# One pair of states per group read out by VectorE in place of GpSimd in a selective-scan kernel

### What is the reference?

```python
dA = jnp.exp(dt_t[:, :, None] * A)                    # 1024 channels x 16 states
h = h * dA + (dt_t * u_t)[:, :, None] * B_t[:, None, :]
y = jnp.einsum('bdn,bn->bd', h, C_t)                  # the readout: times C, summed over states
...
y = jnp.transpose(ys, (1, 0, 2)) + u * D_param
y = y * jax.nn.silu(z)
```

### What does the change do?

Pair 5 of the third chunk (j = 2) becomes "D" where it was "G". All else follows from the table: in each group of two sequences VectorE reads out 20 pairs where it was 19, and GpSimd 12 where it was 13. In the third chunk TensorE's slots for the accumulation become those of a chunk with five D pairs and three G pairs, as in the first two chunks, and the places of the pairs in the two rings shift with the counts.

```diff
-KINDS = ["GDGDGDDD", "GDGDGDDD", "GDGDGGDD", "GDGDDDGD"]
+KINDS = ["GDGDGDDD", "GDGDGDDD", "GDGDGDDD", "GDGDDDGD"]
 D_PAIRS = [[p for p, kind in enumerate(kinds) if kind == "D"] for kinds in KINDS]
 G_PAIRS = [[p for p, kind in enumerate(kinds) if kind == "G"] for kinds in KINDS]
```

### Where does the old version spend its time?

The page is one execution under the profiler, slowest core; times in us unless marked ns, Lnnn a source line. Parts: engine busy times, 40 slices in busy tenths (PEclk is TensorE's granted clock), DMA queues, the critical chain, the costliest instruction groups (busy, mean ns, idle before and its releaser), DMA issues. The chain is left out here.

```text
span 638.9 us, 11327 instructions; the slowest of 8 cores (632.5 to 638.9 us)
## 1 busy us (share of the span) xinstructions
PE 542.6 (85%) x3092; PEld 439.0 (69%) x3092; DVE 547.5 (86%) x751; ACT 438.7 (69%) x970; POOL 477.5 (75%) x223
## 2 busy tenths in 40 slices
PE   2698699779999988999997667897696698999997
PEld 0477589668877677986876655655454487888986
DVE  5384967899999999999999999999995587897764
ACT  1158668988887999789789778687661523484744
POOL 0005995799999999999999999999996364343133
PEclk9799799799999998999998897899796798999999
DMA  7897800002410000530000159000191465132011
GB/s 219 277 247 189 267 1 2 2 1 101 163 38 16 2 17 4 156 108 18 1 18 1 68 178 284 18 1 18 32 291 40 118 170 166 55 100 75 30 37 67
DMA packets 25856, 57.45 MB, mean 90 GB/s; under 512 B 4065, under 2 KB 6529, under 8 KB 25794
## 3 DMA queue, kind: packets, MB, share of 16 engines
q1 hardware_dynamic: 25506, 56.55, 29.5%
q10 hardware_dynamic: 288, 0.18, 0.2%
HBM read 50.28 MB, written 6.44 MB: 89 GB/s over the span
## 5 line engine op out<-in xcount | busy, mean ns | idle before, releaser
L917 POOL TENSOR_TENSOR dbu<-du,bc 128x1024 f32<-128x1024 f32 x128 | 299.2, 2369 | 59.4 <-DVE du L832 59.4
L579 ACT ACTIVATE dA<-dt,c_small 128x256 f32<-128x256 f32 x512 | 213.4, 463 | 46.3 <-DVE hC L771 38.9
L857 DVE TENSOR_TENSOR_SCAN dA<-dA,dbu 128x512 f32<-128x512 f32 x152 | 178.0, 1211 | 4.1 <-POOL dbu L917 3.0
L857 DVE TENSOR_TENSOR_SCAN hS<-dA,dbu 128x512 f32<-128x512 f32 x104 | 121.6, 1204 | 10.8 <-ACT dA L579 8.0
L928 POOL TENSOR_TENSOR hS<-hS,bc 128x1024 f32<-128x1024 f32 x52 | 123.2, 2369 | 7.2 <-DVE hS L857 7.2
L400 PE MATMUL Y<-c_ident,hC 128*128 128x128 f32 x608 | 81.7, 286 | 17.6 <-DVE hC L771 17.6
L771 DVE TENSOR_TENSOR hC<-dA,bc 128x512 f32<-128x512 f32 x152 | 96.2, 673 | 0.3 <-PE Y L400 0.3
L400 PEld LDWEIGHTS Y<-c_ident,hC 128*128 128x128 f32 x608 | 72.8, 148 | 29.0 <-issue 27.5
L400 PE MATMUL Y<-c_ident,hS 128*128 128x128 f32 x416 | 60.0, 294 | 15.3 <-POOL hS L928 15.2
L473 PE MATMUL side<-sh_tile,sh_weights 128*128 128x256 f32 x256 | 63.5, 400 | 9.4 <-ACT dt L655 5.2
L400 PEld LDWEIGHTS Y<-c_ident,hS 128*128 128x128 f32 x416 | 52.5, 153 | 21.5 <-issue 21.0
(11 more groups left out here) (191 smaller groups left out, 808.4 us busy)
## 6 DMA issues: line engine op xcount, KB each, us to landing
bc<-b_scratch SPq DMA_DIRECT2D x31, 512.0 KB, 4.2
ada<-in_adaT SPq DMA_DIRECT2D x8, 512.0 KB, 11.4
sh_tile<-in_x SPq DMA_DIRECT2D x7, 512.0 KB, 7.5
sh_weights<-in_inT SPq DMA_DIRECT2D x6, 512.0 KB, 12.3
c_out_w<-in_outT SPq DMA_DIRECT2D x1, 2048.0 KB, 17.0
o_scratch<-oS SPq DMA_DIRECT2D x8, 256.0 KB, 2.0
c_conv_w<-in_filmW SPq DMA_DIRECT2D x1, 2048.0 KB, 12.5
sh_weights<-in_filmW SPq DMA_DIRECT2D x1, 2048.0 KB, 17.7
```

Of the source, the lines that this page charges most:

```text
L579: last = act.activation(dA[:, q % A_RING, e, :], dt[j % 2][:, e, :], ACT.Exp, scale=C["A"][:, 2 * j + e, n:n + 1])
L857: dve.tensor_tensor_scan(out.rearrange("p e t -> p (e t)"), dA[:, q % A_RING, :, :].rearrange("p e t -> p (e t)"), dbu[(q // 2) % B_RING][ ...
L917: gps.tensor_tensor(dbu[p % B_RING][:, :, :, :], du[j % 2][:, :, :].unsqueeze(1).broadcast_to([P, 2, 2, GT]), bc[:, 0, n:n + 2, :].unsquee ...
```

### How fast was the old version?

| What | Value |
|---|---|
| time, median of 3 (lowest to highest) | 642.07 us (641.49 to 644.26) |
| the profiled execution's own time | 640.46 us |
| its span on the slowest core, core 4 | 638.9 us |
| spans of the eight cores | 632.5 to 638.9 us |
| VectorE busy over the span | 547.5 us (86%) |
| GpSimd busy over the span | 477.5 us (75%) |
| TensorE busy over the span | 542.6 us (85%) |
| ScalarE busy over the span | 438.7 us (69%) |

### What did the forecast say?

The prediction took VectorE, running nearly end to end in the scan, to bound the kernel: 642.1 us plus 5.4 us of added VectorE readouts, less about 1 us taken up by idle time, gave 646.5 us, range 641.5 to 649.5 us.

### Did it help?

The kernel now needs 4.2% more time.

The changed kernel took 671.01 us, the median of six executions (664.85 to 672.71), where the kernel before took 644.3 us in the same comparison: a ratio of 1.0415, 95% interval 1.0377 to 1.0453. That is some 27 us more, and VectorE's added products (4 x 2 x 0.673 us) explain 5.4 of them at most. The kernel before ran six times in that comparison, and its other two executions took 660.86 and 687.05 us.

The account below looks back on a forecast made before the run.

Parts of the forecast that it names:

- The direction: Whole kernel: slower than before, 646.5 us against 642.1; slower by over 0.5% was given a chance of 0.57.
- VectorE runs its program nearly end to end: In the scan: GpSimd's dbu is always there in time; VectorE's 231 scans had 2.4 us idle before them in 390 us.
- VectorE's term, 4 x 2 x 0.673 = 5.4 us less 1: In the scan's four groups: two added VectorE readouts each lie on the path; idle time takes up about 1 us.
- The rival, that GpSimd paces the group and the change is a gain: In the scan: GpSimd's readouts pace groups, VectorE pays 5.4 us from idle time, ending near 640.5 us; no separate chance.
- GpSimd's relief of 9.5 us: In the scan: one 2.369 us readout fewer per group, four groups, off the path; GpSimd runs ahead, then waits for scans.

### Why was the prediction wrong?

Forecast were 646.5 us (641.5 to 649.5), slower by VectorE's added work. The direction held; measured were 671.0 us, and 27 us of loss where 4.4 were forecast. Even the changed kernel's executions with no low clock, 650.4 to 651.4 us, lie above the forecast's range.

**The main cause of the measured outcome is a low granted clock of TensorE.** In the profiled execution of the first comparison four cores spent a long part of the scan at a granted clock of 0.81 of full speed, and in each of the other five some cores had as low a mean clock, about 0.87. From 260 to 360 us a core at 0.81 had TensorE busy 98.73 of 100 us, and VectorE got through 95 instructions; a core of the same execution at 1.00 had TensorE busy 92.85 us, and VectorE got through 110. The first ended at 663.3 us, the second at 648.0. Run again, the same changed kernel took 650.4 to 651.4 us in the three executions of eight in which no core was low. By these executions about 20 of the 27 us go with this clock, and 15 us by the two cores. No run sets the clock by itself: the link is read from cores and executions of one and the same program.

**The step that failed: "VectorE runs its program nearly end to end", so that its addition is all that lies on the path, and TensorE's time and clock count for nothing.** The forecast compared VectorE with GpSimd and left TensorE out, though the row that showed those two full had TensorE at 94.28 of 100 us too, at a granted clock of 0.98. Three engines were near full, and one of them was granted different clocks on cores that ran the same program. At 0.81 TensorE was busy 98.73 of 100 us and VectorE only 84.31; the forecast's range had no room for this.

**VectorE's term, 4 x 2 x 0.673 = 5.4 us less 1, was of the right size, and in the change itself somewhat too large.** With two such products added to each group of the kernel before and nothing else changed, cores that kept their clock went from 636.9 to 642.0 us, 5.1 us. In the change itself, with TensorE's wait for pair 6 taken out by a later slot, they went to 640.0 us, 3.1 us. With that wait left in and 4.3 us of VectorE's time taken off elsewhere, they stood at 642.0 us, 2.8 us below the changed kernel's 644.8.

**A term was missing: TensorE's new slots.** The forecast priced two engines' instructions, and said nothing of TensorE's order. The third chunk, now with five pairs that VectorE reads out, takes another table, by which TensorE waits for pair 6's readout in front of the next group's input projection: idle for 3.84 us where it was 2.85, and then at the 1.2 GHz level (a granted clock of 0.57) for most of 4 us. The kernel before with TensorE's slots moved so that it must wait in this way (3.58 us), and no work added, took a ratio of 1.0073 (1.0040 to 1.0107), 4.6 us on cores that kept their clock. VectorE's 3.1 and these 4.6 make 7.7; the changed kernel's undisturbed cores stand 7.9 us above those of before (644.8 against 636.9).

**The rival, that GpSimd paces the group and the change is a gain, did not come.** GpSimd's relief of 9.5 us turned into waits for VectorE: between 110 and 500 us, on a core that kept its clock, it stood idle for 11.0 us before its products dbu and 9.6 us before its readouts, where it was 5.2 and 1.0 us. One product of 1.26 us more a group on GpSimd did cost a ratio of 1.0055 (1.0029 to 1.0080), 3.9 us on cores that kept their clock: the two engines were balanced, and loading either one costs.

**What stays open is whether the change makes 0.81 more frequent, and by what.** That TensorE's longer gap brings it, by a fall to 1.2 GHz and the return, was thought and fell: with pair 6 added up later, and a gap of 2.51 us, cores went from 1.00 straight to 0.81, and with the long gap alone no core of seven executions had a low clock. That an idle gap has a part in it is not ruled out: in the three profiled executions with 0.81 in mid-scan it began between 255 and 261 us, behind TensorE's idle gap in front of the next group's input projection (3.84, 2.51 and 2.84 us); but cores with the same gap kept 1.00. In their own comparison the kernel before with two VectorE products added a group had low cores in 5 executions of 6, the change with pair 6 added up later in 3 of 4, and the kernel before in 1 of 10. On another chip the changed kernel took 655 us or more with low cores in 5 executions of 8 and the kernel before in 5 of 11. That points to VectorE's load on one chip and hardly on the other, and no run shows a way by which it would act.

### What carries over to other kernels?

Before adding work to one full engine, look at every engine in that stretch, TensorE and its granted clock included: here TensorE, busy 93 of 100 us at full clock, was the slowest one at 0.81. When a difference is several times the work that was moved, read the spans and clocks core by core before looking for waits: cores of one execution that end 15 us apart on equal work have already told where it went. And a table that a change selects by a count (here TensorE's slots by the number of pairs that VectorE reads out) is part of the change, to be priced like the rest.

### What did the runs show of the hardware?

The granted clock has, beside 1.00 and the 1.2 GHz level, a third value of 0.81, held from about 260 us over the next hundred and more. It can begin with TensorE at 1.00 and with no fall to the 1.2 GHz level ahead of it (1.00 from 230 to 255 us, 0.81 from 256 to 270), though with an idle gap of 2.51 us inside that stretch. It came to pairs of cores together (0 and 1, 6 and 7 in one execution) while their neighbours with the same program stayed at 1.00, and in repeats to other pairs.
Held in the last group of the scan, the low clock costs little: in the profiled execution of the kernel before, cores 2 and 3 had mean clocks of 0.921 and 0.917 and ended at 637.9 and 636.3 us, no later than the others. A windows row of its core 2 shows why:

```profile
400.00:440.00 40.00, 38.37 (x200) 27.12 (x199) 37.93 (x44) 30.07 (x67) 40.00 (x18) 0.81 0.04 15
```

In the last group no next group's projections remain to be done, so that TensorE at 0.81 still has some idle time (38.37 of 40 us), and GpSimd stays full. Held on through the attention layer it does cost: cores 4 and 5 of the changed kernel's profiled execution, whose scan took 395.3 us as on undisturbed cores, had 0.81 from 520 to 620 us, where TensorE was busy 99.6 and 97.0 of the 100 us, and ended 4 to 7 us after cores 2 and 3.
